# Placement in a graph layer: column products of 96 moving columns in place of 48

## What was changed

The moving operand of nine of a batch's ten products is read twice in a row, so the product has 96 columns; the second copy goes to the 48 columns of PSUM that the next product writes. The tenth product keeps 48 columns.

```diff
                 for c in range(BATCH):
-                    last = nc.tensor.matmul(E_COLS[n % 3][:, c * WV:(c + 1) * WV], hot_lane[:, n % HOT_SLOTS, :, c],
-                                            win_parts[:, i % 2, :, :, b * BATCH + c].rearrange("p n w -> p (n w)"),
-                                            start=True, stop=True)
+
+                    twice = 2 if c < BATCH - 1 else 1
+                    last = nc.tensor.matmul(E_COLS[n % 3][:, c * WV:(c + twice) * WV], hot_lane[:, n % HOT_SLOTS, :, c],
+                                            win_parts[:, i % 2, :, :, b * BATCH + c].rearrange("p n w -> p (n w)").unsqueeze(1)
+                                            .to_broadcast([ROWS, twice, WV]), start=True, stop=True)
                 last.then_inc(cols_done, 1)
```

## The computation

```python
def _L0_gnn_ref(feat, src, dst, rel, W_rel, b_rel, W_ih, b_ih, b_hh, W1, b1, W2, b2, W3, b3):
    S = feat[src]                                   # 50,000 edges, 256 features
    def edge_nn(x, W, b):
        h = jax.nn.relu(x @ W.T + b)
        return jax.nn.relu(h @ W.T + b)
    msgs = jnp.zeros_like(S)
    for r in range(W_rel.shape[0]):                 # two relations
        msgs = jnp.where((rel == r)[:, None], edge_nn(S, W_rel[r], b_rel[r]), msgs)
    agg = jax.ops.segment_sum(msgs, dst, num_segments=n_nodes)
    gates = agg @ W_ih.T + b_ih + b_hh
    i, f, g, o = jnp.split(gates, 4, axis=-1)
    c = jax.nn.sigmoid(i) * jnp.tanh(g)
    hn = jax.nn.sigmoid(o) * jnp.tanh(c)
    x = jax.nn.relu(hn @ W1.T + b1)
    x = jax.nn.relu(x @ W2.T + b2)
    return x @ W3.T + b3

h = jnp.maximum(_layernorm(x, axis=-1), 0.0)        # x: 50,000 x 256
x = x + _L0_gnn_ref(h, src, dst, edge_type_2, ...)
```

## Baseline

| | us |
|---|---|
| time, median of 3 runs | 2492.32 |
| lowest and highest | 2488.23, 2498.43 |
| profiled execution, its own time | 2501.18 |
| its span in the profile | 2499.5 |
| PE busy (TensorE's products) | 2152.1 |
| DVE busy (VectorE) | 1792.3 |
| ACT busy (ScalarE) | 1634.5 |
| POOL busy (GpSimd) | 1165.0 |
| DMA, mean of the span | 159 GB/s |

### One profiled run, no edit

The page is one execution under the profiler, slowest core; times in us unless marked ns, Lnnn a source line. Parts: engine busy times, 40 slices in busy tenths (PEclk is TensorE's granted clock), DMA queues, the critical chain, the costliest instruction groups (busy, mean ns, idle before and its releaser), DMA issues.

```text
span 2499.5 us, 51857 instructions
## 1 busy us (share of the span) xinstructions
PE 2152.1 (86%) x14224; PEld 1410.9 (56%) x14225; DVE 1792.3 (72%) x4311; ACT 1634.5 (65%) x3366; POOL 1165.0 (47%) x917
## 2 busy tenths in 40 slices
PE   6858676758998989989998989989898999899996
PEld 5747555635555556655555555556555566444443
DVE  7546555546777777777787777777777777678885
ACT  2547555537777777777777777677776777566663
POOL 0047777774554555555555555555545543300000
PEclk7569999879999999999999999999999999999998
DMA  9935555566778888887888888888878887887885
GB/s 388 425 124 101 93 96 95 98 106 112 143 148 152 155 158 159 155 150 144 158 161 150 151 150 157 159 160 157 150 144 158 157 159 140 165 185 174 191 188 137
DMA packets 400606, 396.90 MB, mean 159 GB/s; under 512 B 263738, under 2 KB 343158, under 8 KB 394360
## 3 DMA queue, kind: packets, MB, share of 16 engines
q0 software_dynamic: 91200, 157.34, 40.1%
q1 hardware_dynamic: 306788, 238.12, 36.6%
q10 hardware_dynamic: 2516, 0.14, 0.1%
HBM read 185.88 MB, written 156.97 MB: 137 GB/s over the span
## 4 chain that ended last, share of the span: by engine, by line
PE 52%; issue 16%; DMA 11%; ACT 9%; POOL 5%; SPq 4%; DVE 2%; another core or an unknown queue 0%; POOLq 0%; ACTq 0%; DVEq 0%
PE bank L1472 25%; PE bank L1419 6%; PE bank L1486 4%; DMA a_lo<-row_lo 4%; DMA agg<-summed,scatter_idx 3%; DMA y<-in_x 3%; PE bank L1455 3%; PE bank L1438 3%; PE bank L1511 3%; PE bank L1401 3%; POOL xg L667 3%; POOL agg L655 2%; SPq L605 2%; PE bank L1311 2%; ACT summed L727 1%
## 5 line engine op out<-in xcount | busy, mean ns | idle before, releaser
L655 POOL DMA_INDIRECT agg<-summed,scatter_idx x400 | 637.0, 1593 | 754.7 <-DVE scatter_idx L1147 565.3
L1472 PE MATMUL bank<-a_hi,ihT 128*128 128x512 f16 x2400 | 725.3, 384 | 27.6 <-DMA a_lo<-row_lo 26.4
L667 POOL DMA_INDIRECT xg<-in_x,src_ring x400 | 429.2, 1073 | 268.9 <-DMA src_ring<-src_slot 138.0
L1472 PE MATMUL bank<-a_lo,ihT 128*128 128x512 f16 x1200 | 460.4, 384 | 0.0
L1472 PEld LDWEIGHTS bank<-a_hi,ihT 128*128 128x128 f16 x2400 | 233.8, 99 | 252.4 <-issue 49.7
L1438 PE MATMUL bank<-relT,h_hi 128*128 x1600 | 325.0, 277 | 0.0
L1401 PE MATMUL bank<-ident,xn 128*128 128x128 f32 x800 | 132.4, 290 | 210.9 <-issue 112.7
L1419 PE MATMUL bank<-s_hi,relT 128*128 128x256 f16 x1600 | 300.6, 284 | 0.0
L733 ACT ACTIVATE s_hi<-bank 128x512 f16<-128x512 f32 x200 | 119.7, 599 | 210.0 <-PE bank L1401 185.7
L780 ACT ACTIVATE g_i<-bank,gate_b 128x512 f32<-128x512 f32 x200 | 137.5, 687 | 180.2 <-PE bank L1472 179.0
L1073 DVE SCALAR_TENSOR_TENSOR s_lo<-bank,s_hi 128x512 f16<-128x512 f32 x200 | 137.5, 688 | 159.6 <-ACT s_hi L733 120.1
(11 more groups left out here) (197 smaller groups left out, 4732.7 us busy)
## 6 DMA issues: line engine op xcount, KB each, us to landing
agg_in<-agg SPq DMA_DIRECT2D x100, 512.0 KB
y<-in_x POOLq DMA_DIRECT2D x100, 512.0 KB
out<-y SPq DMA_DIRECT2D x100, 512.0 KB
agg<-zeros SPq DMA_DIRECT2D x24, 2112.0 KB, 15.8
dst_ring<-dst_rows SPq DMA_DIRECT2D x200, 128.0 KB
xg<-in_x,src_ring POOLq DMA_INDIRECT x400
agg<-summed,scatter_idx POOLq DMA_INDIRECT x400
src_ring<-src_slot SPq DMA_DIRECT2D x200, 1.0 KB
```

Of the source, the lines that this page charges most:

```text
L655: nc.gpsimd.indirect_dma_start(out=agg[:, :], out_offset=bass.IndirectOffsetOnAxis(ap=scatter_idx[:, k.slot(8), t:t + 1], axis=0), in_=sum ...
L667: nc.gpsimd.indirect_dma_start(out=xg[:, k.slot(8), t, :], out_offset=None, in_=x[:, :], in_offset=bass.IndirectOffsetOnAxis(ap=src_ring[: ...
L1472: last = nc.tensor.matmul(N_C[c % 2][:, 0:UNIT], lhs, rhs, start=i == 0, stop=i == len(todo) - 1)
```

## A guess before measuring

The prediction took TensorE's chain to bound the placement stage: 360 wide products at 65 ns more each add 23 us to 2492 us, giving 2515 us, range 2476 to 2526 us.

## Measured

Slower: a run takes 1.2% more time than it did.

The changed kernel takes 2522.70 us (2518.11 to 2527.38) against 2495.38 us before (2488.23 to 2501.49): 1.0119 of before by the comparison of all their fast runs, 95% interval 1.0096 to 1.0142. The two medians are 27 us apart; by the interval the change costs 24 to 35 us.

The account below looks back on a forecast made before the run.

Parts of the forecast that it names:

- the stage is TensorE's: Placement stage, before the main loop: TensorE ends last from 34 to 122 us, so all 23 us added lie on the path.
- the strided stream: Placement stage: moving columns 100 elements apart set a column product's 93 ns; each wide product costs up to 93 ns more; slower 0.44.
- the readings by the weight load: Placement stage: weight load sets the 93 ns; unchanged (within 0.5% 0.36) or faster (0.20), together a little likelier than the strided stream.
- the rival: Column products, placement stage: weight load sets 93 ns, hiding 96 columns' 77 ns; time stays 2492 us; within 0.5% 0.36.
- The size of a wide product's cost, 65 ns: Placement stage: added time for each of 360 wide products, taken between 40 and 93 ns; 23 us in all.
- The way to a faster kernel: Placement stage: doubled stream hidden under the load raises the clock; thirty later batches give back about 15 us, 2477 us; faster 0.20.

## Review

### Why the prediction was right, and where it fell short

Main cause: in the placement stage a column product of this kernel is as long as its stream of moving columns, and these are read 200 bytes apart at 1.9 ns a column (48 in 93 ns, 96 in 183 ns: 93 plus the 90 ns that a wide product adds), not at the 0.8 ns of columns that lie side by side. 48 more columns in 360 products, 90 ns each, made the stage 31 us longer and the kernel 27 us by the medians (1.0119 of before).

**That the stage is TensorE's, so that all of the added time lies on the path.** Right. The last pieces of the stage started at 162.02 us instead of 130.91, and the first scatter of the main loop at 214.3 instead of 184.2.

**That the strided stream, and not the number of columns or the weights, sets the 93 ns.** Right as the case on which the forecast stood, though the prediction held the readings by the weight load together to be a little likelier. With the moving columns side by side and nothing else of TensorE's work changed, the 48-column product took 58 ns instead of 93, and ten products, nine of 96 columns, took 0.79 us instead of 1.74. With the weights side by side instead, ten products took 0.91 us, as they do before where they follow a wait. The weak argument was the one for the rival, that a load alone can cost 93 ns since a product with one moving column takes 89: those weights are 100 wide (125x100), the column product's are 128 wide and were loaded in 58 ns or less. A piece, 128 wide too, already had its load and 100 columns done in 80 ns. A load can be priced only by a load of the same shape.

**The size of a wide product's cost, 65 ns.** This term was too small: 90 ns were measured. It was taken in the middle between 40 ns (48 columns at the piece's rate) and 93 ns (the strided stream once more), and no row stood behind the middle. If the stream sets the spacing, twice the stream takes twice the time, and the 93 ns hold next to no fixed part. With 90 ns the sum is 32 us at the end of the stage. The forecast had 23 us and 2515 us; the kernel took 2522.7 us. It lies inside the range of 2476 to 2526 us, but that range held a faster kernel, an unchanged one and a slower one, and ends 3 us above the result: that the time fell into it says little for the size.

**A rival that the prediction did not name: the second copy is written where the next product writes.** It costs nothing. With the copy written to the last product's place a batch took 1.75 us against 1.74.

**The way to a faster kernel, that the doubled stream hides under the weight load and the clock rises.** It didn't come. Nothing was hidden, and the granted clock stayed 0.50 while TensorE ran the hundred products of the first group in 17.62 us without a gap. The clock can rise in this stage, though. With the same products read side by side the granted clock went from 0.50 to 1.00 between 92 and 96 us, and a batch from 0.79 to 0.56 us. With 48 columns once and side by side it stayed 0.50 there, though PE was busy for the whole 4 us in the records. So a PE busy throughout stood beside the lower level of 1.2 GHz in three kernels (the one before, the changed one and this one), and beside a rise to 2.4 GHz in the fourth.

The Trainium skill, Advanced Engine Details and Errata, Memory Cachelines, says that SBUF is read in lines of 16 bytes, that two accesses to a line are needed to absorb its latency, and that a new line for every access costs performance. The 1.9 against 0.8 ns a column agree with the direction. That it is the line, and not the stride as such, no run here separates, as only 2 and 200 bytes were tried. The Trainium skill's page TensorE: Matmul & The Clock Gate, Back-to-back issue gap, gives N / 1.2 ns for N columns at the lower clock, by which an estimate for 96 columns is 80 ns. The product read side by side agrees with 79 ns; the strided one, at 183 ns, does not, and for it the measurement decides.

What stays open is what holds the 48-column product at 58 ns once its stream is dense (48 columns at the piece's 0.8 ns would take 38 ns). Neither the columns nor the clock seem to: 96 columns at the upper clock took 56 ns. Its weights were still 20 bytes apart, while a piece, whose two operands both lie side by side, fell to 45 ns at the upper clock. The load of the scattered weights is therefore a candidate, but it is not shown; both operands side by side was not tried.

### What to carry to other kernels

Before adding columns to a matmul because something else seems to set its spacing, divide the spacing by its columns and compare with a neighbour at the same clock whose moving operand lies side by side: 1.9 against 0.8 ns a column told of a slow stream, and then nothing is hidden. A layout that is dense for TensorE has to be written by someone: here VectorE paid 20 us more for each of four window writes to save TensorE 35 ns on each of 400 products, 14 us in all. A busy PE isn't a dense one, so a PE row at 9.92 of 10 us is no promise of the upper clock. And a merged row's mean can hold waits: forty products in 2.91 us looked like 69 ns each, but a batch inside took 58 ns a product and then waited for VectorE.

### What the runs showed that was not expected

VectorE's scattered writes, expected to cost some us at the start, were far dearer. The same 4,800 elements per partition took 22.79 us instead of 2.66 when successive ones went 96 bytes apart, 4.7 ns against 0.55 ns an element; the 1,280 of a lane mask took 5.8 us instead of 0.82 when they went 256 bytes apart within a lane. These writes took 8.6 and 7.0 times as long.

The window write of the kernel before, and a lane mask of the kernel with its weights side by side, by the chain of waits:

```profile
30.84 2.66 DVE win_parts L965
...
224.09 5.77 DVE hot_lane L973
```

And the upper clock did not halve a dense wide product: 79 ns at the lower level became 56 ns. The 48-column product, at the lower level, took 58 ns. So something that the clock does not scale, or scales less, stands just behind the stream.
